# Causal attention: the subtraction of the row maximum moves from GpSimd to VectorE

## The edit

VectorE does the four subtractions of a group itself, two right behind the maxima of each pair of tiles, and tells ScalarE through the same semaphore. GpSimd keeps only its key tile. Operands, shapes and the in-place update are the same.

```diff
@@ @block.gpsimd of causal_attention
             def group_steps(it, is_last):
-                for c in range(GT):
-                    pool.wait_ge(scores_ready, it * GT + (c + 1))
-                    pool.tensor_tensor(sc[:, c, :, :], sc[:, c, :, :], over(mx[:, c, :], S),
-                                       ALU.subtract).then_inc(shifted, 1)
                 if not is_last:
                     pool.wait_ge(vl.free, it * VT + (v_at("k") + vl.banks))
                     write_keys(pool, 3).then_inc(keys_pool, 1)
@@ @block.vector of causal_attention, take_scores
                 take.wait_taken()
                 for c in (2 * w, 2 * w + 1):
                     dve.tensor_reduce(mx[:, c, :], sc[:, c, :, :], X, ALU.max).then_inc(scores_ready, 1)
+                for c in (2 * w, 2 * w + 1):
+                    dve.wait_ge(scores_ready, it * GT + (c + 1))
+                    dve.tensor_tensor(sc[:, c, :, :], sc[:, c, :, :], over(mx[:, c, :], S), ALU.subtract).then_inc(shifted, 1)
```

## The computation

```python
def _dense_path(x, wq, wk, wv, wo, w1, w2, w3, attn_norm_w, ff_norm_w):
    b, s, d = x.shape                      # 32, 64, 128
    hd = d // H                            # 8
    q = (x @ wq).reshape(b, s, H, hd)
    k = (x @ wk).reshape(b, s, H, hd)
    v = (x @ wv).reshape(b, s, H, hd)
    scores = jnp.einsum('bqhd,bkhd->bhqk', q, k) / np.sqrt(hd).astype(np.float32)
    causal = jnp.tril(jnp.ones((s, s), bool))
    scores = jnp.where(causal, scores, jnp.finfo(scores.dtype).min)
    attn = jax.nn.softmax(scores, axis=-1)
    o = jnp.einsum('bhqk,bkhd->bqhd', attn, v).reshape(b, s, d)
    h = x + rmsnorm(o @ wo, attn_norm_w)
    ffn = jax.nn.silu(h @ w1) * (h @ w3) @ w2
    return h + rmsnorm(ffn, ff_norm_w)
```

## Baseline

| | |
|---|---|
| median of 3 runs | 1755.7 us (1745.43 to 1758.68) |
| the profiled execution | 1746.92 us, span 1745.1 us |
| busy: PE, DVE, ACT, POOL | 1402.2, 1174.4, 778.1, 443.7 us |
| this attention's scores, first to last mask addition | 391.5 to 472.2 us of the span |
| group 1 (391 to 416 us): busy PE, DVE, ACT, POOL; PE clock | 18.70, 16.40, 12.95, 8.97 us; 0.86 |
| group 2 (416 to 441 us): the same | 19.16, 16.49, 13.14, 8.97 us; 0.84 |
| group 3 (441 to 467 us): the same | 19.03, 17.98, 12.52, 8.97 us; 0.82 |
| group 4 and what follows (467 to 501 us): the same | 22.08, 16.54, 13.10, 7.52 us; 0.50 |
| eight transposes of exponentials on PE, group 1 and group 4 | 1.09 us, 1.97 us |

### Its profile

How to read it: one execution, slowest core, us unless ns; L and a number is a source line. 1 busy time by engine, 2 the same in 40 slices (tenths; PEclk the granted TensorE clock), 3 DMA queues, 4 the chain that set the end, 5 groups by cost and what they waited for, 6 DMA issues and landing times. The chain is left out here.

```text
span 1745.1 us, 49522 instructions
## 1 busy us (share of the span) xinstructions
PE 1402.2 (80%) x21115; PEld 934.1 (54%) x21115; DVE 1174.4 (67%) x2676; ACT 778.1 (45%) x1071; POOL 443.7 (25%) x219
## 2 busy tenths in 40 slices
PE   5888776987776459899989989999988998878537
PEld 3555454655544235556555555656555665544337
DVE  4555564666644558887888878888887888567513
ACT  2233212235433116656666656656666666610214
POOL 0001000004320505433244424433244423010044
PEclk9999896998769669999999999999999999988669
DMA  8797002000000877676677667676776767000285
GB/s 294 300 352 292 14 1 68 0 1 1 1 1 18 217 200 174 160 185 167 168 187 172 170 167 175 163 186 169 168 188 164 175 170 164 3 10 1 76 273 183
DMA packets 86997, 243.20 MB, mean 139 GB/s; under 512 B 11970, under 2 KB 32133, under 8 KB 86448
## 3 DMA queue, kind: packets, MB, share of 16 engines
q1 hardware_dynamic: 85296, 237.15, 49.7%
q0 software_dynamic: 1504, 3.17, 0.5%
HBM read 194.63 MB, written 46.11 MB: 138 GB/s over the span
## 5 line engine op out<-in xcount | busy, mean ns | idle before, releaser
L2402 ACT ACTIVATE xa_prob<-xa_ps_e,xa_zero 128x1024 f32<-128x1024 f32 (+1 forms) x416 | 458.4, 1113 | 329.1 <-PE xa_ps_e L2291 327.1
L2437 DVE TENSOR_REDUCE xa_tops<-xa_ps_s 128x1 f32<-128x512 f32 x768 | 486.8, 685 | 40.7 <-PE xa_ps_s L2244 37.2
L2178 POOL TENSOR_TENSOR xa_k_rest<-xa_kf,xa_k_part 128x1601 f32<-128x1601 f32 x32 | 103.4, 3230 | 466.8 <-ACT xa_k_part L2381 466.8
L2244 PE MATMUL xa_ps_s<-xa_keys,xa_qb_top 64*64 64x512 bf16 (+1 forms) x2048 | 171.5, 356 | 56.4 <-DVE xa_tops L2437 46.9
L2304 PE MATMUL xa_ps_o<-xa_prob,xa_vals 128*32 128x192 f32 (+1 forms) x3328 | 205.3, 333 | 3.0 <-ACT xa_prob L2402 1.6
L2291 PEld LDWEIGHTS xa_ps_e<-xa_qb,xa_keys 64*128 64x128 bf16 x6656 | 122.6, 96 | 129.7 <-issue 72.0
L2291 PE MATMUL xa_ps_e<-xa_qb,xa_keys 64*128 64x64 bf16 x6656 | 172.4, 192 | 12.9 <-DVE xa_qb L2457 8.4
L2223 PE MATMUL xa_ps_s<-xa_ctxT,xa_wkT 128*128 128x512 f32 (+1 forms) x256 | 126.9, 586 | 46.1 <-DMA xa_ctxT<-in_ctxT 31.2
L2423 DVE SCALAR_TENSOR_TENSOR xa_kf<-xa_ps_s,xa_bk,xa_mask_row 128x512 f32<-128x512 f32 (+1 forms) x128 | 80.8, 633 | 78.5 <-PE xa_ps_s L2223 77.8
L2229 PE MATMUL xa_ps_s<-xa_wvT,xa_ctxT 128*128 128x128 f32 (+1 forms) x832 | 127.7, 294 | 5.2 <-DVE xa_vals L2468 4.9
L2307 PE MATMUL xa_ps_o<-xa_prob,xa_vals 128*32 128x64 f32 (+1 forms) x3328 | 124.7, 219 | 2.0 <-issue 2.0
(11 more groups left out here) (352 smaller groups left out, 2158.4 us busy)
## 6 DMA issues: line engine op xcount, KB each, us to landing
xa_keys<-xa_keys_by_head SPq DMA_DIRECT2D x192, 400.2 KB
xa_keys_by_head<-xa_k_part SPq DMA_DIRECT2D x96, 400.2 KB, 7.7
xa_ctxT<-in_ctxT_by_chunk SPq DMA_DIRECT2D x16, 1601.0 KB, 9.7
xa_ctxT<-in_ctxT SPq DMA_DIRECT2D x32, 800.5 KB, 5.2
xa_ctx<-in_ctx SPq DMA_DIRECT2D x32, 768.0 KB
moe_weights<-in_L_ffn_w SPq DMA_DIRECT2D x23, 578.0 KB, 5.6
xa_mask_row<-in_mask_row SPq DMA_DIRECT2D x32, 200.1 KB, 5.3
xa_vals<-in_vals_row SPq DMA_DIRECT2D x2, 1664.0 KB, 8.9
```

Source lines behind the costliest of these rows:

```text
L2178: pool.tensor_tensor(k_rest[:, :], kf[:, :], k_part[0][:, :], ALU.subtract).then_inc(rest_ready, 1)
L2244: last = pe.matmul(ps_s[64 * u:64 * u + 64, (k + t) % BANKS, at:at + w], qb_top[x // 2 % 2][rows, 2 * a + u, now], keys[x % 3][rows, 2 * a ...
L2402: act.activation(prob[u % 3][0:r, :], flat(ps_e[0:r, k % 2, :, :]), ACT.Exp, bias=zero[0:r, 0:1], scale=SCALE).then_inc(e_free, 1)
L2437: dve.tensor_reduce(tops[:, PAIRS * t + a, piece:piece + 1], src[:, 0:PIECES[piece][1]], X, ALU.max).then_inc(s_free, 1)
```

## Expected

The prediction took the kernel to be bounded there by a chain changing engines every microsecond or so, not by GpSimd's throughput. Its sum, 3 x 2.3 + 1.3 = 8.2 us, added to 1755.7 gave about 1764 us, range 1755 to 1776.

## Measured

The kernel now needs 0.75% more time.

Over 20 runs the changed kernel took 1763.38 us in the median (1747.77 to 1771.38); the kernel before, over 20 runs of its own beside them, 1747.35 us (1737.17 to 1758.97). The ratio is 1.0075, interval 1.0053 to 1.0098: the change is slower by 0.75%, 13.1 us of 1747.35, with 9.3 to 17.1 us in the interval. The two medians alone are 16.0 us apart, 0.92%, which lies in the interval too.

What follows compares the result with a forecast made beforehand.

Steps and rivals of the forecast that it cites:

- Two subtractions take 2.3 us on VectorE: On VectorE, two back-to-back 128x1024 subtractions were estimated at 2.3 us, from its 1.22 us reduce over the same columns.
- Each loop group grows by 2.3 us, since the key product waits for the second pair's mask addition: In groups 1 to 3, the second pair's masked scores, the key product and all behind it move 2.3 us later.
- The last two subtractions just fit before the first output: The second pair's subtractions fill VectorE's 2.46 us idle time before the first output and the idle stretch ahead of it.
- The last group grows by 1.3 us: In the last group, the third exponential ends 2.6 us later, so its transposes, beginning 1.4 us after it, move 1.3 us.
- Nothing after this stage changes: Behind the four groups the kernel was to stay the same, leaving 8.2 us, half a per cent, in all.
- The rival: the clock falls earlier and costs 6 us a group: TensorE idles longer, its clock falls earlier: some 6 us a group, 18 in three, 1782 us; slower by over 1%: 0.13.

## Review

### Why the prediction held on the time, and where its sum fell short

The prediction was 1764 us, 8.2 us above a first median of 1755.7 us, with a range of 1755 to 1776 and 0.84 for less than 1%. The measured median, 1763.38 us, lies in the range, but its closeness flatters: over more runs the kernel before came to 1747.35 us, and the difference is 13.1 us (9.3 to 17.1), ratio 1.0075 (1.0053 to 1.0098). The direction and "within 1%" held; the size was low, and a first median that stood 8.4 us too high made up for it, which is luck.

**The main cause.** The two subtractions of the first pair stand on VectorE between that pair's maxima and the second pair's mask additions. Those mask additions free the PSUM bank that TensorE's key product (its product for the next group's keys) needs, and the queries and the transposes stand behind the keys in TensorE's order. The mask additions and the key product start 2.27 us later, the key product 7.79 us into the group in place of 5.52, and the three loop groups, of four tiles each, take 27.20, 27.18 and 27.38 us after 24.83, 24.99 and 24.33. Call the stage the four groups together, from the first mask addition to VectorE's copy of the last projection. With only these two subtractions moved, the stage took 109.53 us, against 101.00 before and 110.33 with all four moved; with only the second pair's moved it took 99.74 us. So 8.5 of the stage's 9.3 us come with the first pair's subtractions, and the second pair's cost nothing where they only fill VectorE's idle time before the first output.

The key product is the limit that binds, but not the only one behind those mask additions. In group 1 the third tile's transposes begin 1.87 us later (15.25 us into the group after 13.38), and the next group's score products take 0.51 us more; that is the group's 2.37 us. Two runs took the key product's limit away, one by doing one mask addition ahead of the first pair's subtractions with TensorE's later idle time filled, one by filling TensorE's wait in the change so that its queries ran at the upper clock level. In both, the transposes began at 14.67 us and the group took 26.16 us, 1.3 above the kernel before: there the third tile's subtraction, which follows the second pair's late mask additions, sets the time.

**Step by step.**

- *Two subtractions take 2.3 us on VectorE.* 2.35 us for two, 1.22 us for one: right. GpSimd took 1.90 us for one, 1.56 times as long. The Trainium skill, "GPSIMD Engine Reference", section 3.1, gives 1.96 for the same kind of operation over 2048 columns; at 1024 columns this trace shows less.
- *Each loop group grows by 2.3 us, since the key product waits for the second pair's mask addition.* The path is right and the size close, 2.5 us in the mean: 2.37, 2.19 and 3.05, sum 7.6 us against the predicted 6.9. The shift of the key product is 2.27 us; 1.38 us of it show as longer idle time (3.23 after 1.85), the rest as second-pair score products that took 2.02 us in place of 1.12. What goes beyond it is TensorE's clock: VectorE's wait for the next group's score products was 1.18, 1.77 and 1.26 us before and 1.69, 1.63 and 1.75 us after, 0.9 us in sum, and within group 1 0.35 us comes back (the first output 1.92 us later, not 2.27).
- *The last two subtractions just fit before the first output.* Right: the reciprocal of group 1 starts with no idle time before it and the key copy and a key tile done, and the second still waits 0.49 us for TensorE.
- *The last group grows by 1.3 us.* Too small: 1.72 us. The third exponential ends 2.5 us later within the group, against 2.6 predicted; less the 1.4 us of room that the transposes had, the prediction's own figures give 1.2, not 1.3. And the sum took TensorE's transposes of the third tile to be released by that exponential alone. They also need a bank that ScalarE frees when it copies the second tile's transposes, and in ScalarE's list those copies stand behind the third exponential; the trace names them as the releaser, with 1.95 us of idle time, and the transposes start 1.75 us later within the group.
- *Nothing after this stage changes.* This is the step that the measurement leaves open. The stage accounts for 9.3 us by the profiles; the whole kernel's difference is 13.1 us, and 9.3 is the lower end of its interval. Outside the stage the two profiled executions spent 1644.1 us before and 1643.9 us after, which shows nothing to explain. But the change's profiled execution, 1756.04 us, was one of its fastest, 7.3 us under the median and beaten by four of the twenty runs, while that of the kernel before, 1746.92 us, was at its median. What a usual execution of the change spends more, and where, no profile shows. The code outside the stage varies by as much: over the seven kernels profiled, whose edits all lie inside the stage, the time ahead of group 1 was 389.94 to 398.19 us and that behind the stage 1251.18 to 1255.83 us. With the five other variants, too, the whole kernel's ratio was 2 to 8 us above what the stage had grown by, so a small cost elsewhere isn't ruled out.
- *The rival: the clock falls earlier and costs 6 us a group.* The mean granted clock of the loop groups did fall, from 0.86, 0.84 and 0.82 to 0.79, 0.75 and 0.75, but the costly case did not come about: in the change the second half of each loop group still runs at the upper level, where eight transposes take 1.09 us. But the danger was real. With one of the second pair's mask additions put ahead of the first pair's subtractions, which brought the key product back to 5.52 us, TensorE stood idle 1.76 us later in the group and then ran at the lower level: the transposes took 1.97 us, a loop group 30.9 us, the stage 120.73 us and the kernel 1.6% more than before (1.0114 to 1.0205). With two unused matmuls in that idle stretch the groups took 26.16, 26.17 and 26.65 us, the stage 102.98 us. So the clock's own share was some 4.7 us a group, not 6; 4.1 of the 17.7 us gained came in the last group, which the fill took to the upper level and which had run at the lower one before, too.

**Was it the clock in the change as well?** Only in part. With TensorE's longer wait filled by unused matmuls, group 1 had its queries at the upper level (1.02 us in place of 1.91) and took 26.16 us: 1.0 of its 2.37 us gone, the other 1.3 still there against the group before, which had keys and queries at the lower level. Groups 2 and 3 of that run took 30.8 us, since the clock fell later in them, so filling this wait was no remedy. Four subtractions a group on VectorE, with and without unused matmuls, have thus been seen at 102.98, 110.33, 116.34 and 120.73 us of stage: order and clock decide, not the amount.

### What to carry to other kernels

When work moves to an engine with free time, look up what stands behind it in that engine's list and which bank or buffer that work frees: two subtractions a group cost 8.5 us ahead of the mask additions and nothing behind the last maxima. Check a releaser's other conditions as well, since a bank freed by another engine's later instruction can be the one that binds. And where TensorE's stretches of work are short, read the durations of one repeated instruction in each stretch (1.09 or 1.97 us here) before a reordering is judged: the stage took 110.33 us with the change, 120.73 in an order that freed the bank earlier but let the clock fall, and 102.98 in that order with two unused matmuls a group. A fill in the wrong wait did harm, 116.34 us.

### What the runs showed of the hardware

- The granted clock fell from 1.00 to 0.50 about 1 us after an idle stretch of 1.76, 1.83 and 1.89 us, in the three loop groups of the run with one mask addition ahead of the first pair's subtractions; with 1.98 us of unused matmuls in that stretch it stayed at the upper level in all three. In the run of the change with TensorE's wait for the mask additions filled, it fell to 0.50 in groups 2 and 3 some 2 us after an idle stretch of 1.17 us. Neither stretch was the longest of its group: some 2.5 us before the second pair's score products are in every kernel here.
- GpSimd and VectorE slow each other where both write key tiles at once. In group 1 of the changed kernel:

```profile
407.50 0.69 DVE L1551 TENSOR_TENSOR attn_keys<-attn_kT,attn_own 128x512 f32<-128x512 f32 x1
407.54 1.54 POOL L1551 TENSOR_TENSOR attn_keys<-attn_kT,attn_own 128x512 f32<-128x512 f32 x1 [18.38 <-DVE attn_kT L1738]
...
408.60 1.03 DVE L1551 TENSOR_TENSOR attn_keys<-attn_kT,attn_own 128x512 f32<-128x512 f32 x1
```

Before, GpSimd's key tile began 2.5 us behind VectorE's first one, beside no such instruction, and took 1.04 us; VectorE's takes 0.68 us undisturbed. Here VectorE's first one, started 0.04 us ahead of GpSimd's, still takes 0.69 us, GpSimd's takes 0.50 us more, and VectorE's next one, started at 408.60 while GpSimd's ran until 409.08, takes 0.35 us more. The Trainium skill, "SBUF — State Buffer", section "Who interferes with whom", states that a VectorE instruction with two SBUF inputs contends with a GpSimd instruction that reads SBUF; this trace agrees, with those 0.50 and 0.35 us. It cost nothing here, as both had time to spare.
